# A graph layer on one core: the preamble in another order

## Chip, cores, metric

One core of a Trainium2 chip runs the whole kernel. The metric is the device time in microseconds of one execution; lower is better.

## The reference, cut to what matters

6250 nodes with 256 features, 100000 edges sorted by destination. The rows are normalized, pass through a graph attention layer (8 heads of 32) and a linear attention, both of which are added to the input, and then through a routed two-expert network. Only the first line below lies in the part that the change touches, with what the attention layer needs of it.

```
xn = layernorm(x)                              # preamble: statistics, power -1/2, normalize
h = xn @ W;  a_src, a_dst = h . att_src, h . att_dst   # preamble: "project", 272 columns
e = leaky_relu(a_src[src] + a_dst[dst])        # from here on: main loop, edge by edge
out = segment_sum(softmax_by_dst(e) * h[src], dst)
x = x + out + bias + linear_attention(xn)
x = x + two_expert_ffn(layernorm(x))
```

## The kernel before, in words

The nodes are 49 tiles of 128 rows (the last one is short). The kernel is written engine by engine, each with its own list in program order and semaphores between them; there is no scheduler, so the order in the source is the order on the engine.

**Preamble.** SP loads x in the groups of `LOADS`: four of 4 tiles, four of 8, and the last tile (`load_x`, L433 to L435). For each group, VectorE makes `statistics` (L1276, L1279, L1281), Pool raises variance plus epsilon to the power -1/2 (`deviation`, L584), and VectorE applies it (`normalize`, L1287). TensorE then turns two tiles at a time (`turn`, L963) and multiplies each tile by W and by two columns a head that give the attention scores (`project`, L971). ScalarE copies the turned tiles (L735) and the products (`h_out`, L743) out of PSUM. The products stand in a ring of 16 tiles, from which SP stores the table of node rows in DRAM, four tiles at a time (`store_table`, L485, 13 stores), and Pool keeps the scores (`keep`, L615). The two columns a head of W come from `headatt` (L1328, VectorE, which waits for the 256 attention numbers, `att_in`) and eight small matmuls (L1006).

Between these lie the tables of the main loop. A step is a lot of 512 edges against a block of 128 destinations. `last_destinations`, `moved_steps` and `tiles_of_steps` (VectorE L1293, L1298 to L1302, L1306 to L1309) with `count_blocks` and `sum_moved` (TensorE L977, L981 to L984) find which lot belongs to which block; `tables_of_steps` (L1313 to L1321) writes the three tables of addresses from banks 4 and 7 of PSUM. `turn_srcs` (L992) turns the 100000 source indices into the same two banks, after the tables have been made, and VectorE casts them into `srci` (L1350, L1351, semaphore `srci_made`). Pool's `row_gathers` (L619) fetch the destinations of the lots, and VectorE makes `dlb` of them (L1354, `dlb_made`). Pool also splits two biases in three bf16 parts (`in_parts`, L606 to L609) and copies the identity into the operand of a later matmul (`eyes`, L623).

**What SP does at the end of the preamble, in this order:** the 11th table store, two copies of indices (`stage`, L488, which wait for `srci_made`), the store of `dlb` (L498, which waits for `dlb_made`), the 12th and the 13th table store, and the last store of xn.

**Main loop.** Pool gathers 128 node rows at a time from the table (L668, four for a lot, 782 in all) into four lot buffers. It begins when all table stores have landed, the last scores are kept and the first indices are there, and waits for a free lot buffer afterwards. TensorE, VectorE and ScalarE weigh and sum the rows, with the linear attention put in between. After that come the second normalization, the routing and the two experts, which the change doesn't touch.

Of the kernel before, what the change touches and what calls it, by code (L numbers as in the profile page):

```python
# [43 lines left out]
NT = -(-N // P)  # L44
# [32 lines left out]
LOADS = [(4 * g, 4) for g in range(4)] + [(16 + 8 * g, 8) for g in range(4)] + [(NT - 1, 1)]  # L77
# [15 lines left out]
def gps_layer(nc, x, src, dst, gW, g_as, g_ad, g_bias, wq, bq, wk, bk, wv, bv, wo, bo, Wr, br, W1, b1, W2, b2,  # L93
              gamma, beta, out, table, src_pad, dst_pad, asrc_tab, smax_tab, xn_d, xa_d, dst_rows, spread):
    with ExitStack() as ctx:
# [332 lines left out]
        def _(sp):  # L428
# [10 lines left out]
            with nc.allow_non_contiguous_dma(reason="256 numbers"):  # L439
                for k, w in enumerate((g_as, g_ad)):  # L440
                    sp.dma_start(attc[:, k, :], w.rearrange("(m h) f -> (h f) m", m=C)).then_inc(att_in, 16)
            load_x(1)
            load_x(2)
            with nc.allow_non_contiguous_dma(reason="the last destination of each lot of edges"):
                sp.dma_start(ld_i, dst[0:WHOLE * QUAD * P].rearrange("(t e) -> e t", e=QUAD * P)[QUAD * P - 1:QUAD * P, :]).then_inc(ld, 16)
            load_x(3)
            load_x(4)
            def pad(k, a, b, done):
# [10 lines left out]
            for g in range(5, len(LOADS)):  # L459
                load_x(g)  # L460
# [97 lines left out]
        def _(pool):  # L558
# [29 lines left out]
            link(pool.iota(place[:], [[0, 1]], base=0, channel_multiplier=1, allow_small_or_imprecise_dtypes=True))  # L588
            link(pool.iota(bnum, [[0, 1]], base=1, channel_multiplier=1, allow_small_or_imprecise_dtypes=True))
            link(pool.iota(bthr, [[0, 1]], base=P, channel_multiplier=P, allow_small_or_imprecise_dtypes=True))  # L590
            deviation(1)
            link(pool.iota(step1, [[1, KW], [0, QUAD]], base=0, channel_multiplier=0, allow_small_or_imprecise_dtypes=True))
            link(pool.iota(kcol, [[P, SC]], base=0, channel_multiplier=1, allow_small_or_imprecise_dtypes=True))
            deviation(2)
            link(pool.iota(iota_f[:], [[1, P]], base=0, channel_multiplier=0, allow_small_or_imprecise_dtypes=True))
# [29 lines left out]
            deviation(3)  # L625
# [4 lines left out]
            deviation(4)  # L630
# [3 lines left out]
            deviation(5)  # L634
            pool.wait_ge(wts, 16 * WEIGHTS)
            in_parts(bks, bk_parts)
            keep(2)
# [5 lines left out]
            deviation(6)  # L643
            pool.wait_ge(setup_dve, 8)
            pool.wait_ge(padded, 32)
            keep(4)
            row_gathers(range(0, 4))
            deviation(7)
            keep(5)
            row_gathers(range(4, SC))  # L650
            deviation(8)
            for g in range(6, QUADS):
                keep(g)
                eyes(7 * (g - 5), 7 * (g - 4))
            keep(QUADS)
# [74 lines left out]
        def _(act):  # L730
# [21 lines left out]

            act.wait_ge(wg_turned, 1)
# [200 lines left out]
        def _(pe):  # L954
# [55 lines left out]
            for r in range(PAIRS + 1):  # L1010
# [9 lines left out]
                if r == 20:  # L1020
# [238 lines left out]
        def _(dve):  # L1259
# [63 lines left out]
            statistics(0)  # L1323
            dve.wait_ge(const, 4)
# [5 lines left out]
            normalize(0)  # L1330
# [372 lines left out]
```

## Time and profile before

| | us |
|---|---|
| median of 3 runs | 1492.22 (1489.18 to 1492.83) |
| the profiled execution | 1490.49 |
| its span, first to last instruction | 1488.6 |
| first gather of the main loop in it | 83.22 |
| last gather of the main loop in it | 1067.3 |

In the profiled execution the time outside the span is 1.9 us. All positions below are microseconds from the span's start. TensorE is busy for 85% of the span, VectorE for 65%, Pool for 63%, ScalarE for 34%.

### The profile page before, as it was taken

What the parts mean: (1) busy time and instruction counts of PE and PEld (TensorE: products, weight loads), DVE (VectorE), ACT (ScalarE), POOL (GpSimd) and SP (SyncE); (2) the same over time, 40 slices, a digit from 0 to 9 for tenths busy, and PEclk for the clock granted to TensorE, in tenths of its full rate; (3) what the DMA queues carried; (4) which work ended last, traced back from release to release, by engine and by line L of the source; (5) the groups of instructions that cost most, each with busy time, mean ns of one, the idle gap of its engine ahead of it and who ended that gap; (6) DMA issues with size and microseconds to landing.
All of it is one profiled execution on the core that took longest, in us unless ns stands there. A gap on an engine that the chain in (4) does not pass through costs nothing.

```text
span 1488.6 us, 26979 instructions
## 1 busy us (share of the span) xinstructions
PE 1270.8 (85%) x5880; PEld 935.8 (63%) x5881; DVE 962.8 (65%) x2596; ACT 500.6 (34%) x1443; POOL 933.7 (63%) x1048
## 2 busy tenths in 40 slices
PE   7957777777888877989889889999867999999997
PEld 5735555555666656767667677777624666666765
DVE  6765556656666766877888888888895342342342
ACT  3633223323333333433334334334346112112111
POOL 4767777777777776777777777777583342232331
PEclk9979999999999999999999999999989999999999
DMA  9855556666656655656666566666402000000000
GB/s 280 303 154 148 148 149 152 151 151 151 154 155 154 160 152 122 166 151 157 155 158 155 159 155 165 153 160 168 108 1 64 14 25 18 16 23 18 18 25 18
DMA packets 128189, 183.43 MB, mean 123 GB/s; under 512 B 29347, under 2 KB 102964, under 8 KB 128116
## 3 DMA queue, kind: packets, MB, share of 16 engines
q0 software_dynamic: 37792, 106.28, 27.8%
q10 hardware_dynamic: 48444, 44.82, 12.5%
q1 hardware_dynamic: 41912, 31.87, 6.9%
q8 instruction: 15, 0.25, 0.1%
q14 instruction: 26, 0.21, 0.0%
HBM read 162.78 MB, written 20.51 MB: 123 GB/s over the span
## 4 chain that ended last, share of the span: by engine, by line
PE 41%; POOL 15%; DMA 15%; issue 14%; DVE 11%; DVEq 2%; ACT 1%; SPq 1%; POOLq 0%; ACTq 0%
DMA work<-table,idx 14%; POOL work L668 14%; PE bank L1240 11%; PE bank L1058 11%; PE bank L1250 6%; PE joint L1250 6%; PE bank L1140 2%; PE bank L1112 2%; DVE held L1430 1%; DVE held L1287 1%; PE joint L1048 1%; DVE work L1559 1%; DVE held L1552 1%; DVE work L1423 1%; DVE work L1276 1%
## 5 line engine op out<-in xcount | busy, mean ns | idle before, releaser
L668 POOL DMA_INDIRECT work<-table,idx x782 | 742.7, 950 | 246.2 <-issue 223.9
L1058 PE MATMUL bank<-work 128*128 128x264 f32 x1952 | 512.8, 408 | 57.9 <-DVE held L1430 55.7
L1058 PEld LDWEIGHTS bank<-work 128*128 128x128 f32 x1952 | 376.2, 199 | 147.6 <-issue 68.8
L1423 DVE TENSOR_TENSOR work<-work,bank 128x1024 f32<-128x1024 f32 x244 | 297.2, 1218 | 16.7 <-ACT bank L787 7.4
L785 ACT ACTIVATE work<-work 128x32 f32<-128x32 f32 x244 | 55.9, 229 | 620.0 <-DVE work L1416 614.9
L1048 PE MATMUL joint<-parts,work 128*128 x976 | 118.9, 246 | 101.0 <-ACT work L779 99.4
L1048 PEld LDWEIGHTS joint<-parts,work 128*128 128x128 bf16 x976 | 76.6, 100 | 172.3 <-issue 156.8
L1240 PE MATMUL bank<-held,work 128*128 (+1 forms) x416 | 170.6, 568 | 0.7 <-DVE work L1629 0.7
L945 ACT ACTIVATE work<-bank,work 128x512 f32<-128x512 f32 (+1 forms) x104 | 68.7, 661 | 267.0 <-PE bank L1240 266.5
L1412 DVE TENSOR_TENSOR work<-work,bank 128x32 f32<-128x32 f32 x244 | 45.5, 186 | 151.3 <-SPq L511 139.9
L715 POOL TENSOR_TENSOR work<-work,half 128x1 f32<-128x1 f32 x49 | 35.3, 721 | 172.0 <-DVE work L1657 168.3
L779 ACT COPY work<-joint 128x512 f32<-128x512 f32 x244 | 138.0, 566 | 9.0 <-DVE bank L1407 9.0
L1430 DVE TENSOR_TENSOR held<-held,bank 128x264 f32 x244 | 103.7, 425 | 56.4 <-PE bank L1058 38.3
L1240 PEld LDWEIGHTS bank<-held,work 128*128 128x128 f32 x416 | 76.5, 190 | 87.6 <-issue 86.9
L1650 DVE TENSOR_TENSOR work<-joint,work 128x256 f32<-128x256 f32 x25 | 10.6, 425 | 161.2 <-PE joint L1250 161.1
L1402 DVE TENSOR_SCALAR work<-work,place 128x512 bf16<-128x512 bf16 x244 | 89.3, 367 | 0.0
L1407 DVE TENSOR_REDUCE bank<-joint 128x64 f32<-128x192 f32 x244 | 87.8, 360 | 2.4 <-PE joint L1048 2.4
L1250 PE MATMUL joint<-work 128*128 128x256 f32 (+1 forms) x400 | 88.8, 378 | 0.0
L1250 PEld LDWEIGHTS joint<-work 128*128 128x128 f32 (+1 forms) x400 | 75.3, 188 | 16.3 <-issue 5.7
L1250 PE MATMUL bank<-work 128*128 128x256 f32 x384 | 85.1, 378 | 0.0
L709 POOL TENSOR_TENSOR work<-work 128x256 f32<-128x256 f32 x49 | 35.7, 729 | 78.4 <-DVE work L1642 78.4
L1250 PEld LDWEIGHTS bank<-work 128*128 128x128 f32 x384 | 72.6, 189 | 10.6
(228 smaller groups left out, 1494.6 us busy)
## 6 DMA issues: line engine op xcount, KB each, us to landing
work<-dst_rows ACTq DMA_DIRECT2D x244, 128.0 KB
work<-table,idx POOLq DMA_INDIRECT x782
table<-work SPq DMA_DIRECT2D x12, 528.0 KB, 5.2
xn_d<-held SPq DMA_DIRECT2D x6, 1024.0 KB, 7.7
work<-xn_d ACTq DMA_DIRECT2D x24, 256.0 KB
work<-in_x_dram ACTq DMA_DIRECT2D x24, 256.0 KB
out_dram<-work SPq DMA_DIRECT2D x48, 128.0 KB, 1.7
held<-in_x_dram SPq DMA_DIRECT2D x4, 1024.0 KB, 10.4
```

What stands on the lines that cost most here:

```text
L668: pool.indirect_dma_start(out=gath[:, QUAD * j + t, :], out_offset=None, in_=table[:, :], in_offset=bass.IndirectOffsetOnAxis(ap=idx[:, BO ...
L779: act.copy(oh[j % 4], aside[:, :, PART:ASIDE]).then_inc(oh_made, 1)
L785: act.activation(ev, eu[j % 2], ACT.Relu).then_inc(eu_pos, 1)
L945: act.activation(hT[:, k, 0:n], bank[k % 4][:, 0:n], ACT.Gelu, bias=b1s[:, k:k + 1]).then_inc(hid_out, 1)
L1048: last = pe.matmul(aside[:, t, :], oht[j % 2][:, t, :], parts[:, bass.ds(b, ASIDE)], start=True, stop=True)
L1058: last = pe.matmul(bank[SUMS][:, 0:ROW], oh[j % 4][:, t, :], wgt[j % 2][:, t, :], start=(t == 0), stop=(t == QUAD - 1))
L1240: last = pe.matmul(bank[k % 4][:, 0:n], w1s[:, e, c, j * P:j * P + P], xTv[:, c, bass.ds(4 * P * g, n)], start=(c == 0), stop=(c == C - 1))
L1250: last = pe.matmul(bank[4 + t][0:min(P, n - t * P), 0:D], hT[:, k, t * P:min(t * P + P, n)], w2s[:, k, :], start=(k == 0), stop=(k == EJ - 1))
L1402: dve.tensor_scalar(oht[j % 2], dlr[:, QUAD * (j % 4):QUAD * (j % 4) + QUAD, :], place[:], None, ALU.is_equal).then_inc(oht_made, 1)
L1407: dve.tensor_reduce(ads_bank(j), of, AX_X, ALU.add).then_inc(ads_made, 1)
L1423: dve.tensor_mul(w, h, p_bank(j).unsqueeze(3).broadcast_to([P, QUAD, HEADS, FH])).then_inc(weighed, 1)
L1430: dve.tensor_add(sums, sums, bank[SUMS][:, 0:ROW]).then_inc(added, 1)
```

## The change

Eight edits, all in the preamble:

- the first load of 4 tiles becomes two of 2, so there are ten groups instead of nine; what belonged to group g belongs to g + 1, for g from 1 on;
- SP doesn't load the attention vectors; ScalarE issues these two transfers at the start of its own list;
- Pool raises the second group directly behind its first small constants, and writes `step1` (a constant of 1024 columns) behind group 2, which are the same tiles as before;
- Pool splits the first bias (`in_parts(bks, ...)`) before it raises tiles 24 to 31, not behind that;
- Pool raises tiles 40 to 47 and 48 before the second half of the row gathers; the copies of the identity all come in one run, ahead of the last four `keep`s;
- VectorE makes `headatt` behind `normalize(0)`;
- VectorE makes the statistics of the last tile ahead of the normalization of tiles 40 to 47, and `tables_of_steps` after all normalizing;
- TensorE turns the source indices after pair 23 of tiles, not after pair 20.

```diff
-LOADS = [(4 * g, 4) for g in range(4)] + [(16 + 8 * g, 8) for g in range(4)] + [(NT - 1, 1)]
+LOADS = [(0, 2), (2, 2)] + [(4 * g, 4) for g in range(1, 4)] + [(16 + 8 * g, 8) for g in range(4)] + [(NT - 1, 1)]
...
             load_x(0)
             sp.dma_start(wg[:, :, 0:D], gW.rearrange("(c p) f -> p c f", p=P)).then_inc(wg_in, 16)
-            with nc.allow_non_contiguous_dma(reason="256 numbers"):
-                for k, w in enumerate((g_as, g_ad)):
-                    sp.dma_start(attc[:, k, :], w.rearrange("(m h) f -> (h f) m", m=C)).then_inc(att_in, 16)
...
             deviation(0)
             link(pool.memset(zeros[:], 0.0))
             link(pool.iota(place[:], [[0, 1]], base=0, channel_multiplier=1, allow_small_or_imprecise_dtypes=True))
+            deviation(1)
...
-            deviation(1)
-            link(pool.iota(step1, [[1, KW], [0, QUAD]], base=0, channel_multiplier=0, allow_small_or_imprecise_dtypes=True))
             link(pool.iota(kcol, [[P, SC]], base=0, channel_multiplier=1, allow_small_or_imprecise_dtypes=True))
             deviation(2)
+            link(pool.iota(step1, [[1, KW], [0, QUAD]], base=0, channel_multiplier=0, allow_small_or_imprecise_dtypes=True))
+            deviation(3)
...
             pool.tensor_copy(srcs_f, srcs_i).then_inc(srcs_cast, 1)
-            deviation(5)
             pool.wait_ge(wts, 16 * WEIGHTS)
             in_parts(bks, bk_parts)
+            deviation(6)
             keep(2)
...
             eyes(0, 7)
-            deviation(6)
+            deviation(7)
+            keep(4)
+            keep(5)
             pool.wait_ge(setup_dve, 8)
             pool.wait_ge(padded, 32)
-            keep(4)
             row_gathers(range(0, 4))
-            deviation(7)
-            keep(5)
+            keep(6)
+            deviation(8)
+            deviation(9)
+            keep(7)
             row_gathers(range(4, SC))
-            deviation(8)
-            for g in range(6, QUADS):
+            keep(8)
+            for k in range(1, EYES):
+                eyes(7 * k, 7 * k + 7)
+            for g in range(9, QUADS + 1):
                 keep(g)
-                eyes(7 * (g - 5), 7 * (g - 4))
-            keep(QUADS)
...
+            with nc.allow_non_contiguous_dma(reason="256 numbers"):
+                for k, w in enumerate((g_as, g_ad)):
+                    act.dma_start(attc[:, k, :], w.rearrange("(m h) f -> (h f) m", m=C)).then_inc(att_in, 16)
             act.wait_ge(wg_turned, 1)
...
-                if r == 20:
+                if r == 23:
                     turn_srcs()
...
             statistics(0)
+            normalize(0)
             dve.wait_ge(const, 4)
             dve.wait_ge(att_in, 32)
...
-            normalize(0)
-            for g in range(1, 4):
+            for g in range(1, 5):
                 statistics(g)
                 normalize(g)
...
             tiles_of_steps()
-            normalize(6)
+            normalize(7)
+            statistics(8)
+            statistics(9)
+            normalize(8)
+            normalize(9)
             tables_of_steps()
-            for g in range(7, len(LOADS)):
-                statistics(g)
-                normalize(g)
```

TensorE at the end of the preamble. Before, L963 turns tiles, L971 projects and L992 turns the source indices (the last L971 row is tiles 47 and 48):

```order
L963 MATMUL bank<-ident,held 128x128 x4
L992 MATMUL joint<-ident,work 128x128 x4
L992 MATMUL bank<-ident,work 128x128 x2
L992 MATMUL bank<-ident,work 128x16
L971 MATMUL joint<-wg,held 128x272 x2
L971 MATMUL bank<-wg,held 128x272 x2
L963 MATMUL bank<-ident,held 128x128 x4
L971 MATMUL bank<-wg,held 128x272 x4
L963 MATMUL bank<-ident,held 128x128 x2
L971 MATMUL joint<-wg,held 128x272 x2
L971 MATMUL bank<-wg,held 128x272 x4
```

Now, with L968, L976 and L997 for the same three:

```order
L968 MATMUL bank<-ident,held 128x128 x4
L976 MATMUL bank<-wg,held 128x272 x4
L968 MATMUL bank<-ident,held 128x128 x2
L976 MATMUL joint<-wg,held 128x272 x2
L976 MATMUL bank<-wg,held 128x272 x2
L997 MATMUL joint<-ident,work 128x128 x4
L997 MATMUL bank<-ident,work 128x128 x2
L997 MATMUL bank<-ident,work 128x16
L976 MATMUL bank<-wg,held 128x272 x2
```

The turning of the indices moved from three pairs ahead of the last tile to directly ahead of the last tile.

SP at the same place after the change, where the order is that of before (L483 are the table stores, the last one of one tile, L486 the indices, L496 `dlb`):

```order
L483 DMA table<-work 128x4x264 [waits table_stored0,ht_out]
L486 DMA idx<-srci 128x16 [waits srci_made]
L486 DMA idx<-srci 128x16
L496 DMA dst_rows<-work 128x8x128 [waits dlb_made]
L483 DMA table<-work 128x4x264 [waits table_stored1,ht_out]
L483 DMA table<-work 128x264 [waits table_stored0,ht_out]
L476 DMA xn_d<-held 128x256 [waits xn_stored0,xn_made]
```

Nothing moved here: the last two table stores stand behind the indices and `dlb`.

## Rows read from the trace of the kernel before

**Rows 1.** One line of the kernel (the gathers): duration ns min/median/max; idle before, us, times

```profile
L668 POOL DMA_INDIRECT work<-table,idx x782: 942/946/1316, 83.2 to 1067.3; - x196
  issue: 223.9, 735
  SPq L509: 18.4, 46
```

**Rows 2.** Chain of waits in order of time: start us, us, what

```profile
0.70 3.62 DMA held<-in_x_dram
...
78.98 3.41 DMA table<-work
```

**Rows 3.** Timeline of SP, 73 to 84 us: start us, us, engine line, operation, count

```profile
76.26 1.20 SPq L488 DMA_DIRECT2D idx<-srci  x2
77.50 0.59 SPq L498 DMA_DIRECT2D dst_rows<-work  x1
78.19 1.19 SPq L485 DMA_DIRECT2D table<-work  x2
```

**Rows 4.** Timeline of VectorE, 64 to 80 us

```profile
69.89 5.40 DVE L1287 TENSOR_SCALAR held<-held,work 128x256 f32<-128x256 f32 x1 [2.28 <-POOL work L584]
75.21 0.68 DVE L1350 CAST srci<-joint 128x512 int32<-128x512 f32 x1
...
76.16 1.21 DVE L1354 TENSOR_TENSOR work<-work 128x1024 bf16<-128x1024 int32 x1
79.39 1.11 DVE L1360 TENSOR_REDUCE work<-aa 128x8 f32<-128x392 f32 x1 [2.03 <-POOL aa L615]
```

**Rows 5.** Timeline of TensorE, 57 to 80 us

```profile
59.69 1.08 PE L971 MATMUL joint<-wg,held 128*128 128x272 f32 x4
...
61.96 2.00 PE L971 MATMUL bank<-wg,held 128*128 128x272 f32 x8
64.90 0.66 PE L963 MATMUL bank<-ident,held 128*128 128x128 f32 x4 [0.94 <-DVE held L1287]
65.39 1.08 PE L971 MATMUL joint<-wg,held 128*128 128x272 f32 x4
...
70.85 1.18 PE L971 MATMUL joint<-wg,held 128*128 128x272 f32 x4
...
73.22 2.00 PE L971 MATMUL bank<-wg,held 128*128 128x272 f32 x8
...
75.62 1.08 PE L971 MATMUL joint<-wg,held 128*128 128x272 f32 x4
```

**Rows 6.** Timeline of Pool and VectorE, 6 to 17 us

```profile
6.53 1.03 POOL L584 TENSOR_TENSOR work<-work,half 128x4 f32<-128x4 f32 x1 [2.40 <-DVE work L1281]
8.27 0.63 DVE L1328 TENSOR_SCALAR work<-kbmask,work 128x8 f32<-128x8 f32 x4 [1.90 <-POOL work L589]
8.81 1.38 DVE L1287 TENSOR_SCALAR held<-held,work 128x256 f32<-128x256 f32 x4
...
13.32 3.31 DVE L1287 TENSOR_SCALAR held<-held,work 128x256 f32<-128x256 f32 x4 [1.20 <-POOL work L584]
```

**Rows 7.** Timelines of Pool, TensorE's loads and VectorE, 38 to 59 us (PEld: loads of weights)

```profile
38.52 1.95 POOL L584 TENSOR_TENSOR work<-work,half 128x8 f32<-128x8 f32 x1 [5.99 <-DVE work L1281]
40.10 0.59 POOL L606 CAST work<-work 65x256 bf16<-65x256 f32 x1
40.48 0.08 PEld L981 LDWEIGHTS joint<-work,ones 48*1 48x1 f32 x2 [0.20 <-DVE work L1302]
40.58 4.08 DVE L1287 TENSOR_SCALAR held<-held,work 128x256 f32<-128x256 f32 x8 [0.15 <-POOL work L584]
44.57 0.24 POOL L615 COPY aa<-work 128x64 f32<-128x64 f32 x1
...
55.39 0.60 DVE L1313 SCALAR_TENSOR_TENSOR work<-joint,work 1x256 f32<-1x256 f32 x1
...
58.27 0.41 DVE L1321 TENSOR_SCALAR brow_aa<-joint 1x256 int32<-1x256 f32 x1
```

More of the change, by code:

```diff
@@ L438, in _ @@
             sp.dma_start(wg[:, :, 0:D], gW.rearrange("(c p) f -> p c f", p=P)).then_inc(wg_in, 16)
-            with nc.allow_non_contiguous_dma(reason="256 numbers"):
-                for k, w in enumerate((g_as, g_ad)):
-                    sp.dma_start(attc[:, k, :], w.rearrange("(m h) f -> (h f) m", m=C)).then_inc(att_in, 16)
             load_x(1)
             load_x(2)
+            load_x(3)
             with nc.allow_non_contiguous_dma(reason="the last destination of each lot of edges"):
                 sp.dma_start(ld_i, dst[0:WHOLE * QUAD * P].rearrange("(t e) -> e t", e=QUAD * P)[QUAD * P - 1:QUAD * P, :]).then_inc(ld, 16)
-            load_x(3)
             load_x(4)
+            load_x(5)
             def pad(k, a, b, done):
@@ L458, in _ @@
             sp.dma_start(srcs_i[rows:rows + 1, SRC - 1, 0:EDGES % P], src[EDGES // P * P:EDGES].rearrange("(p e) -> p e", p=1)).then_inc(srcs_in, 16)
-            for g in range(5, len(LOADS)):
+            for g in range(6, len(LOADS)):
                 load_x(g)
@@ L623, in eyes @@
                 pool.tensor_copy(partv[:, a:b, PART:ASIDE], ident[:].unsqueeze(1).broadcast_to([P, b - a, P])).then_inc(eyes_made, 1)
-            deviation(3)
+            deviation(4)
             keep(0)
@@ L629, in _ @@
             link(pool.memset(bsum_parts[:], 0.0))
-            deviation(4)
+            deviation(5)
             keep(1)
@@ L1329, in _ @@
             last.then_inc(headatt_made, 1)
-            normalize(0)
-            for g in range(1, 4):
+            for g in range(1, 5):
                 statistics(g)
                 normalize(g)
-            statistics(4)
+            statistics(5)
             last_destinations()
-            normalize(4)
-            statistics(5)
-            moved_steps()
             normalize(5)
             statistics(6)
+            moved_steps()
+            normalize(6)
+            statistics(7)
             tiles_of_steps()
-            normalize(6)
+            normalize(7)
[3 more added lines that the diff above has]
+            normalize(9)
             tables_of_steps()
-            for g in range(7, len(LOADS)):
-                statistics(g)
-                normalize(g)
             dve.wait_ge(srcs_turned, 1)
```

## The prediction

> **What bounds the kernel now.** I read first where the preamble hands over to the main loop. The row of the gathers [rows 1] runs from 83.2 to 1067.3 us: 782 gathers of 0.946 us, each behind about 0.30 us of issue (223.9 over 735), and only 18.4 us in which Pool waits for a free lot buffer. 782 times 1.25 is 977 of the 984 us. So Pool's gathers pace the main loop nearly from end to end, and what comes after waits for the last one. A preamble that lets the first gather start x us sooner moves the end by about x us; nothing else that the change touches lies behind 83 us.
>
> What lets the first gather go? In the chain of waits [rows 2] it is the landing of the last table store, issued at 78.98, 3.41 us on its way, landed at 82.39; the first gather follows 0.83 us later, at 83.22. Its data, the projection of tile 48, was ready when it was issued; SP had just finished the indices, `dlb` and the 12th table store [rows 3]. Behind that stands TensorE, which projects a pair of tiles in 2.27 us (59.69 to 61.96 in [rows 5]), with two gaps near the end: 65.39 - 61.96 = 3.43 us for a pair, 1.16 over, where it waits for the normalizing of tile 41 (the 0.94 in the row between), and 75.62 - 73.22 = 2.40 us, where the turn is of one tile only and some 2.05 would do, 0.35 over. The second is the normalizing of the last tile: one tile needs 0.35 us (1.38 for four at 8.81 [rows 6]) and took 5.40 [rows 4], as Pool's identity copies ran beside it.
>
> **The change part by part**, in the order of time, each as a shift of the first gather.
>
> *The first rows.* 512 KB landed 3.62 us after their issue [rows 2]. For 256 KB the bounds are half of that, 1.81, and 3.62; I take 3.5, near the upper one, since the last table store with 132 KB still took 3.41 [rows 2]. So VectorE starts at 4.2, not 4.32. The Trainium skill, page "DMA: Bandwidth & Descriptors", section "Anatomy of one DMA", gives about 2.0 us plus bytes over 436 GB/s, an estimate of 2.6 us here; the sum would be 0.9 us lower by it. It is not what the 132 KB in this trace did. From there, for two tiles: statistics and hand-over 1.35, a little over half of the 2.2 that four took from the landing at 4.32 to the power at 6.53 [rows 2, 6]; the power 0.75, between half and all of the 1.03 for four; two tiles normalized in 0.7, and 0.1 to start them: 2.9. `headatt` 0.55 (8.27 to 8.81). The second two tiles 2.9 again, and 0.2 for Pool's small constants beside them. 4.2 + 2.9 + 0.55 + 2.9 + 0.2 = 10.75, where tiles 4 to 7 came up at 10.2 (8.81 + 1.38). What is saved, the wait for the attention vectors (VectorE could have gone on at 7.65, behind the power's end at 7.56, and did at 8.27), is spent on a second round to Pool. Nothing changes behind that: `step1` still follows the power of tiles 4 to 7, and their normalizing, 3.31 us at 13.32 where 1.38 would do, is held up by it as before. TensorE starts on tile 0 some 2 us sooner, then has no tile 4: this buys nothing. Bounds: -1.2 (landing after 1.81, attention vectors there) to +1.1; I take **+0.5**.
>
> *The first bias ahead of the power.* These Pool copies, 40.10 to 44.57, 4.5 us [rows 7], now fall into the 5.99 us in which Pool stood idle before the power at 38.52 [rows 7]. They run beside the normalizing of tiles 16 to 23. The same copies beside eight other tiles made 4.08 us of 2.76 (twice 1.38), at 40.58 [rows 6, 7], so 1.3 us for a whole overlap and nothing for none. That delay reaches TensorE: `sum_moved` waits for VectorE's `moved_steps` (0.20 us at 40.48 [rows 7]), with no slack. I take a third: **+0.4**, bounds 0 and 1.3.
>
> *Powers first, step tables last.* Nine short instructions of tables, 55.39 to 58.68, 3.3 us [rows 7], leave VectorE's way ahead of tiles 40 to 48, and Pool has done 4.5 us of its copies earlier. Tiles 40 and 41, which TensorE awaited until 64.90, are then normalized some 3 us sooner or more, where 1.16 would do. The last tile comes with them, and no longer beside the identity copies. Both of TensorE's gaps close: **-1.5** (1.16 + 0.35). The copies and the last `keep`s have slack: TensorE is slower. The step tables' new place costs nothing: VectorE has nothing to do between the last normalizing and the turned indices at 77. If that cover went they would cost up to their 3.3 us.
>
> *The source indices late.* On TensorE they cost 0.92 us (65.39 to 70.85 is 5.46, less 4.54 for two pairs), before as after. The pair of tiles 46 and 47 thus starts at 75.62 + 0.5 + 0.4 - 1.5 - 0.92 = 74.1 and its matmuls leave TensorE at 75.95 (1.84 of the 2.27 are the two projections); indices turned at 76.9. Then everything that SP has queued ahead of the last store starts from there. VectorE casts them: 76.26 - 75.21 = 1.05 [rows 3, 4], so SP issues two copies of indices at 78.05, 1.20 us; `dlb` is ready at 76.9 + 0.1 + 0.95 + 1.21 = 79.2; its store goes out at 79.3 for 0.59; the 12th table store at 79.9 for 0.6 (half of 1.19, [rows 3]); the 13th at 80.5. Tile 48, projected at 76.9 to 77.8 and copied by ScalarE, would have been ready at 78.4. Before, the casts began at 75.21, since the indices had been turned at 70.9, and SP stood ready for the last tile. So SP, in order, holds the last store back by **+2.1**. It lands at 80.5 + 3.4 = 83.9 and the gathers start at 83.9 + 0.83 = 84.8, 1.6 us later than 83.2. VectorE's own chain of maxima starts at the end of `dlb`, 79.2, where it was 79.39 [rows 4]: no loss there.
>
> *Sum:* +0.5 + 0.4 - 1.5 + 2.1 = +1.5, with roundings 1.6. Against the profiled execution's 1490.49 that is 1492.1. This execution lay 1.7 us below the median of the runs, 1492.22, so the forecast as a median is 1493.8. A measurement of this kernel can tell from no change about 0.3%, 4.5 us: this is **no change that can be measured**.
>
> **The rivals.**
>
> *The early start comes through.* If the first rows land at the lower bound (-1.2) and the copies of the bias don't meet the normalizing, while SP's store waits as computed: -1.2 + 0 - 1.5 + 2.1 = -0.6, 1491.6. For it: nothing ahead of the 256 KB in the queues. Against: 3.41 us for 132 KB [rows 2].
>
> *SP is not in the way.* If the small issues take 0.40 us, as the 13th store's did (from 78.98 [rows 2] to 79.38, the end of the two in [rows 3]), rather than 0.6, the four in front of it take 1.6 instead of 2.4 us and +2.1 becomes +1.3; with the early start too, -1.2 + 0 - 1.5 + 1.3 = -1.4, 1490.8. More than 4.5 us faster would need both, and another 3 us from a wait that I see nowhere: the preamble's TensorE is busy throughout.
>
> *Pool locks VectorE out (the slow side).* The place is the normalizing of tiles 16 to 23, near 32 us. If the bias copies leave VectorE no gap, it stands still until they end, as at 69.89, where one tile took 5.40 us beside back-to-back copies [rows 4]. It would end up to 4.5 us later, near 39, and `sum_moved`, which has no slack, some 4 us later: +1.6 - 0.4 + 4.0 = +5.2, 1497.4, slower by over 0.3%. It decides from 3.3 us of lockout on. Against it: the very same copies at 40.10 held the normalizing up by 1.3 us only, as they wait on each other between. The Trainium skill, page "SBUF — State Buffer", section "Who interferes with whom", says that VectorE in a two-port mode and Pool exclude each other, whoever comes first keeps the port for its instruction, and the other fully blocks. By that rule 4.5 us of copies could cost 4.5 us; the row at 40.58 bears out a part, the row at 69.89 all of it.
>
> *The weights land late.* Pool now waits for them ahead of the power of tiles 24 to 31. The trace tells only that they were there at 40.10. If they landed at 40, the power would come at 44.5 to 46.1, tile 25 would be normalized by 47.2, and TensorE, which turned it at 45.6, would lose 1.6 us: +2.8, 1495.0. Against it: at 40.10 Pool began them the moment the power let go of it, so they had most likely been there for some time.
>
> *The start is absorbed.* If one of the 46 waits for a lot buffer [rows 1] stems from something that the first gather does not move, the shift is lost there: 1492.2.
>
> **How the numbers follow.** The forecast has a chance of 0.46, the early start 0.15, SP out of the way 0.1, the lockout 0.05, late weights 0.08, absorption 0.1, and something outside these 0.06, as likely faster as slower. All but the lockout and the rest stay within 4.5 us of 1492.22. Faster by over 0.3% gets 0.07: half of the rest, 0.03, and 0.04 of the two fast cases, which the runs' own spread (3.0 below the median) can carry across. Slower gets 0.07: 0.03 of the rest and 0.04 of the lockout. Within 0.3% stays 0.86. The range takes in the cases from 1490.8 to 1495.0 with some 2 us of that spread on either side: 1488.8 to 1497.2.
>
> **What would show it.** Tiles 4 to 7 come up on VectorE within 1 us of 10.1; `step1` still stands beside their normalizing; no wait of TensorE for VectorE behind 50 us; the pair of tiles 46 and 47 starts near 74; SP's last two table stores follow `dlb` without a pause, the last one over 1.5 us behind ScalarE's copy of tile 48; the first gather starts at 84 to 85.5. I am wrong if the first gather starts before 82, if its time is not the landing of the last table store, or if the gathers from first to last take other than about 984 us.

## The result, and the profile after

| | kernel before | changed kernel |
|---|---|---|
| median, measured side by side, 13 runs each | 1490.68 (1487.45 to 1492.83) | 1496.45 (1493.44 to 1500.05) |
| ratio, 95% interval | | 1.0034 [1.0024, 1.0044] |
| the profiled execution, and its span | 1490.49, 1488.6 | 1497.62, 1495.4 |
| first and last gather in it | 83.2, 1067.3 | 86.9, 1072.6 |

The change makes the kernel slower by 0.34%, 5 to 6 us. The median lies in the range, but the change lies just across the 0.3% that I had set as the bound of "no change" (the interval, 0.24 to 0.44%, holds both sides of it), and on the side to which I gave 0.07. My sum said 1.6 us later.

The prediction put the whole effect into the first gather (one line of the changed kernel, columns as in [rows 1]):

```profile
L670 POOL DMA_INDIRECT work<-table,idx x782: 942/949/1315, 86.9 to 1072.6; - x196
  issue: 225.0, 738
```

It starts at 86.9, 3.7 us later than in [rows 1], where I said 84.8. From there Pool paces the loop as before. From first to last gather are 985.7 us (984.1 before), behind the last 422.8 (421.3). These last two differences are not the change: two more profiles of the kernel before, below, have 985.4 and 984.8, 424.1 and 424.6.

What released the first gather? Chain of waits of the changed kernel, 76 to 90 us: start us, us, what.

```profile
77.95 0.44 PE joint L997 x4
...
78.87 0.69 DVE srci L1356
...
79.94 0.55 SPq L486
...
81.87 0.53 SPq L483
...
82.49 3.61 DMA table<-work
...
86.92 0.97 POOL work L670
```

Before, the chain behind the last store led to the projections. Now it leads through SP's queue: indices turned, cast, two copies of indices, the store of `dlb` (L496), the 12th table store (L483), and only then the 13th at 82.49, which lands 3.61 us later. This is the queue that the prediction worked out. SP's own timeline shows it without a pause, where [rows 3] began at 76.26:

```profile
79.94 1.20 SPq L486 DMA_DIRECT2D idx<-srci  x2
81.18 0.59 SPq L496 DMA_DIRECT2D dst_rows<-work  x1
81.87 1.19 SPq L483 DMA_DIRECT2D table<-work  x2
```

From the start of the pair 46 and 47 to the first gather are 10.97 us; before 7.60 (75.62 to 83.22), forecast 10.7. So this half stands. The other half doesn't: that pair should have started at 74.1. Timeline of TensorE in the changed kernel:

```profile
30.22 0.50 PE L982 MATMUL joint<-work,ones 1*48 1x195 f32 x2 [1.47 <-DVE work L1298]
30.65 2.82 PE L976 MATMUL bank<-wg,held 128*128 128x272 f32 x8
33.28 1.12 PE L968 MATMUL bank<-ident,held 128*128 128x128 f32 x4
34.19 1.63 PE L976 MATMUL joint<-wg,held 128*128 128x272 f32 x4
35.66 1.08 PE L976 MATMUL bank<-wg,held 128*128 128x272 f32 x4
...
41.65 1.06 PE L986 MATMUL joint<-work,ones 48*1 48x256 f32 x2
...
42.97 1.94 PE L989 MATMUL bank<-ones,work 48*128 48x1 f32 x16
44.84 3.35 PE L976 MATMUL bank<-wg,held 128*128 128x272 f32 x8
47.99 1.06 PE L968 MATMUL bank<-ident,held 128*128 128x128 f32 x4
48.85 1.14 PE L976 MATMUL joint<-wg,held 128*128 128x272 f32 x4
...
73.46 0.60 PE L968 MATMUL bank<-ident,held 128*128 128x128 f32 x4
...
75.73 0.38 PE L968 MATMUL bank<-ident,held 128*128 128x128 f32 x2
75.95 1.08 PE L976 MATMUL joint<-wg,held 128*128 128x272 f32 x4
```

At the end the pairs follow each other every 2.27 us without any wait for VectorE: both gaps of [rows 5] are closed, as forecast. But compare the groups of 8 projections: 2.00 us in [rows 5], here 2.82 at 30.65 and 3.35 at 44.84, and turns of 1.12 and 1.06 instead of 0.60, with the same shapes and counts. Windows of 30 to 36 and 42 to 50 us tell why (stretch; us; busy time of PE, PEld, DVE, ACT, POOL; then the granted clock, DMA share, GB/s):

```profile
30.00:36.00 6.00, 5.78 (x20) 4.25 (x21) 4.26 (x10) 1.50 (x4) 4.76 (x8) 0.72 0.69 187
...
42.00:50.00 8.00, 8.00 (x37) 6.18 (x36) 7.86 (x29) 4.22 (x8) 5.28 (x12) 0.79 1.08 372
```

TensorE's granted clock was 0.72 and 0.79 of full speed on average; in the profile of before it was 1.00 in both. Taken by single microseconds it was 0.50, the level of 1.2 instead of 2.4 GHz, from 32 to 35 us and from 46 to 48 us. It fell twice: during the projections at 30.65, behind 1.47 us in which TensorE had waited for the last destinations, and during those at 44.84, behind the sixteen one-column products of `sum_moved` and without any wait ahead. The first makes 1.8 us: 30.65 to 35.66 is 5.01, where the same work at full clock takes 3.2 (1.84, 0.44 and 0.92). Of these 1.8 us only 1.0 is lost against an execution without the fall, as TensorE waits for VectorE there instead: the same stretch takes 4.05 us in a later profile of the changed kernel, `a2_after` (30.80 to 34.85). The second makes 1.64: from the one-column products to the projections of the next but one pair, 42.97 to 48.85, are 5.88 us, where a later profile of the kernel before with the full clock, `b3_before`, has 4.24 (40.80 to 45.04).

### The profile page after: what moved, and what is told of

Its sections match the earlier page's. It is cut to its first block, busy times and chain, and to the rows that moved or that the text cites. A ratio compares the mean times of both kernels' runs of the same rounds, so it can differ in the third digit from the quotient of the medians.

```text
span 1495.4 us, 26983 instructions
## 1 busy us (share of the span) xinstructions
PE 1280.0 (86%) x5880; PEld 942.1 (63%) x5881; DVE 959.1 (64%) x2597; ACT 501.2 (34%) x1443; POOL 936.0 (63%) x1049
## 4 chain that ended last, share of the span: by engine, by line
PE 44%; POOL 16%; issue 14%; DMA 13%; DVE 9%; DVEq 2%; SPq 1%; ACT 0%; POOLq 0%; ACTq 0%
POOL work L670 16%; DMA work<-table,idx 13%; PE bank L1063 11%; PE bank L1245 11%; PE joint L1255 6%; PE bank L1255 6%; PE bank L1145 2%; PE bank L1117 2%; PE bank L976 2%; DVE held L1436 1%; PE joint L1053 1%; DVE work L1565 1%; DVE held L1558 1%; DVE work L1429 1%; DVE work L1408 1%
```

## The experiments

Twelve more runs follow: nine new kernels, the changed kernel once more (`a2_after`) and the kernel before twice more (`b2_before`, `b3_before`). Every profile is one execution; "first gather" is read from it, the ratio to the kernel before from the timed runs beside it. The 13th is the last table store. Where the indices are turned after pair 23, the pair 46 and 47 starts 0.92 us sooner by that alone, and tile 48 doesn't.

| kernel | ratio [95%] | first gather | pair 46/47 | 13th store: issue, to landing | clock 30-36, 42-50 |
|---|---|---|---|---|---|
| before, as predicted from | | 83.2 | 75.62 | 78.98, 3.41 | 1.00, 1.00 |
| `b2_before` | single run | 82.9 | 76.21 | 79.57, 2.51 | 1.00, 0.57 |
| `b3_before` | single run | 82.2 | 74.60 | 77.96, 3.40 | 1.00, 1.00 |
| changed | 1.0034 [1.0024, 1.0044] | 86.9 | 75.95 | 82.49, 3.61 | 0.72, 0.79 |
| `a2_after` | 1.0037 [1.0022, 1.0052] | 88.6 | 77.50 | 84.04, 3.75 | 1.00, 0.59 |
| `e1_turn20` | 1.0019 [1.0008, 1.0030] | 85.6 | 76.81 | 80.17, 4.64 | 0.72, 0.79 |
| `e2_first_four` | 1.0038 [1.0025, 1.0051] | 87.6 | 75.86 | 82.40, 4.35 | 1.00, 0.79 |
| `e3_bias_behind` | 1.0038 [1.0021, 1.0056] | 86.9 | 75.91 | 82.46, 3.58 | 0.72, 0.79 |
| `e4_before_turn23` | 1.0028 [1.0014, 1.0043] | 85.3 | 74.45 | 80.95, 3.55 | 1.00, 0.79 |
| `e5_wide` | 1.0014 [1.0002, 1.0027] | 87.0 | 76.07 | 82.61, 3.60 | 0.72, 0.79 |
| `e6_late_only` | 1.0012 [1.0000, 1.0025] | 83.4 | 76.17 | 79.5, 3.0 | 1.00, 0.79 |
| `e7_late_wide` | 1.0029 [1.0018, 1.0040] | 81.9 | 75.19 | 78.55, 2.54 | 1.00, 1.00 |
| `e8_att_sp` | 1.0021 [1.0012, 1.0031] | 87.0 | 75.90 | 82.47, 3.68 | 1.00, 0.57 |
| `e9_late_att_sp` | 0.9992 [0.9982, 1.0003] | 81.7 | 74.92 | 78.29, 2.58 | 1.00, 0.79 |

The gather phase is 982.5 to 985.7 us long in all of them and what follows it 421.3 to 425.4.

### The order on SP, undone and alone

`e1_turn20` is the changed kernel with the source indices turned after pair 20 again:

```diff
-                if r == 23:
+                if r == 20:
                     turn_srcs()
```

> The changed kernel with the source indices turned after pair 20 again. Theory SP: in the changed kernel 2.5 us of the 3.7 by which the first gather is late (86.9 against 83.2 us) come from SP holding the last table store back until the indices and dlb are issued. Then the first gather starts near 84.4 us and the median falls by 2 to 3 us. Theory clock: the loss lies in two stretches (30 to 36 and 44 to 50 us) where TensorE was granted 0.81, 0.62 and 0.72 of its clock instead of 1.00, which this edit, behind 65 us, does not touch; if that were all, the first gather would stay at 86 to 87 us. Both can hold: then 84.4 us, and the two stretches stay slow.

`e4_before_turn23` is the opposite, the kernel before with this edit of the change alone:

```diff
-                if r == 20:
+                if r == 23:
                     turn_srcs()
```

> The kernel before with one edit, the source indices turned after pair 23 instead of 20. Theory SP: TensorE reaches pair 23 about 0.9 us sooner, the casts, indices, dlb and two table stores follow in SP's order, and the first gather is 1.5 to 2.5 us later than 83.2, at 84.7 to 85.7, the median up by as much. Rival: SP had slack, since the casts before also waited until 75.2 for the last tile's normalizing; then under 0.7 us. No slow stretch of TensorE's clock ahead of 80 us by either.

Timeline of SP in `e4_before_turn23`:

```profile
78.36 1.20 SPq L488 DMA_DIRECT2D idx<-srci  x2
79.61 0.59 SPq L498 DMA_DIRECT2D dst_rows<-work  x1
80.30 1.19 SPq L485 DMA_DIRECT2D table<-work  x2
```

and its chain of waits, the last store and the first gather:

```profile
80.95 3.55 DMA table<-work
...
85.33 1.04 POOL work L668
```

The pair 46 and 47 starts earlier than in any profile of before, 74.45, since the indices no longer stand ahead of it; the first gather starts 2.5 us later than the mean of the three profiles of before (82.8). In these three the last store goes out 3.36 us behind the start of the pair. Here, with the 0.92 us of the indices in between, that would be 78.73; it goes out at 80.95, so SP holds it back by 2.2 us. Ratio 1.0028 [1.0014, 1.0043]: this edit alone makes a large part of the change's loss. Undone, the ratio falls from 1.0034 and 1.0037 to 1.0019 [1.0008, 1.0030], by about a half of the loss; the intervals allow both. In the one profile of `e1_turn20` the last store goes out at 80.17, again 3.36 us behind the pair, on ScalarE's copy of tile 48 and no longer on SP's other work, but its landing took 4.64 us, the longest of all, so that the first gather, 85.6, shows 1.3 us of the 2.1 that this order was forecast to cost.

### The first rows and the bias

`e2_first_four` takes the first four tiles in one load again (with what hangs on the number of groups):

```diff
-LOADS = [(0, 2), (2, 2)] + [(4 * g, 4) for g in range(1, 4)] + [(16 + 8 * g, 8) for g in range(4)] + [(NT - 1, 1)]
+LOADS = [(4 * g, 4) for g in range(4)] + [(16 + 8 * g, 8) for g in range(4)] + [(NT - 1, 1)]
```

> The changed kernel with the first load of four tiles undivided, one statistics and one power for it, all else as changed. Theory front: the early start of TensorE and its gap of over 1 us before 16 us make the later fall of the clock, so both slow stretches go and the first gather comes 1.5 to 3 us sooner, near 84.5 us. Theory bias: the fall at 44 to 50 us comes from what is around sum_moved, later by 1 us through the bias copies; then at most the first stretch (30 to 36 us) goes, and the first gather stays within 1 us of 86.9, since moved_steps is late all the same.

`e3_bias_behind` splits the first bias behind the power of tiles 24 to 31, as before:

```diff
             pool.tensor_copy(srcs_f, srcs_i).then_inc(srcs_cast, 1)
+            deviation(6)
             pool.wait_ge(wts, 16 * WEIGHTS)
             in_parts(bks, bk_parts)
-            deviation(6)
```

> The changed kernel with the first bias split behind the power of tiles 24 to 31, as in the kernel before. Theory bias: the normalizing of tiles 16 to 23 takes 3.35 us again instead of 4.09, moved_steps ends near 40.6; if the second slow stretch hangs on that, it goes and the first gather comes about 2 us sooner. Theory front: both slow stretches stay, TensorE is late by itself at sum_moved, and the first gather stays within 0.5 us of 86.9.

Neither changes the time: 1.0038 both, first gathers at 87.6 (of which 0.7 is a longer landing) and 86.9. With the undivided load the statistics of tiles 4 to 7 start at 10.44, in the changed kernel at 10.34: dividing it gains next to nothing. The bias has its local effect. Timeline of VectorE, normalizing of tiles 16 to 23 and the last of `moved_steps`, in the changed kernel:

```profile
31.81 4.09 DVE L1292 TENSOR_SCALAR held<-held,work 128x256 f32<-128x256 f32 x8 [1.74 <-POOL work L582]
...
40.66 0.74 DVE L1307 TENSOR_SCALAR work<-work 48x1024 f32<-48x1024 f32 x1
```

and in `e3_bias_behind`:

```profile
31.80 3.35 DVE L1292 TENSOR_SCALAR held<-held,work 128x256 f32<-128x256 f32 x8 [1.73 <-POOL work L582]
...
39.91 0.74 DVE L1307 TENSOR_SCALAR work<-work 48x1024 f32<-48x1024 f32 x1
```

VectorE is 0.75 us sooner at `moved_steps`, but `sum_moved` starts at 41.61 instead of 41.65. TensorE itself was late by then, through the first fall of its clock, and the two delays lay side by side. Taking one away left the other.

### The clock, looked for in the kernel before

`b2_before` is the kernel before, unchanged, profiled again.

> The kernel before once more, for a second profile. In its first profile TensorE kept the full clock through the whole preamble; the four kernels of the first round, one of them the kernel before with one edit behind 65 us, all showed 0.50 of the clock for 3 to 4 us, from about 1 us behind the sixteen one-column matmuls of sum_moved. Theory change: the kernel before stays at 1.00 there. Theory chance: the fall belongs to both kernels and comes in some executions, and this profile may show it, with the first gather near 85 us instead of 83.2.

Windows of 42 to 50 us in `b2_before`, and then its TensorE timeline (L971 projects, L963 turns):

```profile
42.00:50.00 8.00, 8.00 (x26) 6.35 (x26) 5.90 (x24) 4.38 (x8) 7.10 (x16) 0.57 1.05 361
```

```profile
40.58 2.21 PE L984 MATMUL bank<-ones,work 48*128 48x1 f32 x16
42.72 4.00 PE L971 MATMUL bank<-wg,held 128*128 128x272 f32 x8
46.51 1.06 PE L963 MATMUL bank<-ident,held 128*128 128x128 f32 x4
...
49.98 0.60 PE L963 MATMUL bank<-ident,held 128*128 128x128 f32 x4
...
65.89 0.60 PE L963 MATMUL bank<-ident,held 128*128 128x128 f32 x4
```

The same fall, longer, in the unchanged kernel. It costs 3.32 us: from the one-column products to the turn at 49.98 are 9.40 us, in `b3_before` 6.08. Yet the pair 46 and 47 starts only 1.61 us behind that of `b3_before`, which kept its clock. The products had started 0.22 us sooner; the other 1.5 us need another account. The wait for tile 41, 0.94 in [rows 5], is gone (the turn at 65.89 has none ahead of it), and that for the last tile too: that much of the lost time went into the gaps. (The first gather, 82.9, comes only 0.7 us behind that of `b3_before`, since the last store landed 0.9 us faster.) So the change did not bring this fall. It took away the slack that had absorbed a part of it.

`a2_after`, the changed kernel again and timed, shows a fall that costs as much, without that slack.

> The changed kernel once more, for a second profile and a second comparison. Theory: the loss ahead of the first gather is the same in every execution, so the first gather comes at 86.5 to 87.5 again; its clock falls both near 31 and near 45 us. The ratio to the kernel before is 1.003 to 1.004 again. Rival: 86.9 was one draw, and another profile shows under 85.5.

Its TensorE timeline:

```profile
41.60 1.06 PE L986 MATMUL joint<-work,ones 48*1 48x256 f32 x2 [0.69 <-DVE work L1307]
...
42.92 3.20 PE L989 MATMUL bank<-ones,work 48*128 48x1 f32 x16
46.05 4.00 PE L976 MATMUL bank<-wg,held 128*128 128x272 f32 x8
...
50.45 1.08 PE L976 MATMUL joint<-wg,held 128*128 128x272 f32 x4
```

From 42.92 to 50.45 are 7.53 us, 3.29 more than 4.24; the forecast's 74.1 and 3.3 make 77.4, and the pair 46 and 47 starts at 77.50. Here the first fall is absent, and still `sum_moved` starts at 41.60, not sooner than 41.65: TensorE waits 0.69 us for `moved_steps` instead. So the first fall and VectorE's delay cost the same time, once. The timed runs repeat the result, 1.0037 [1.0022, 1.0052].

`b3_before` is a third profile of the kernel before.

> The kernel before, a third profile. In the second the clock fell for 6 us behind sum_moved, in the first not. Theory: the fall comes in most executions (it was there in eight of ten profiles of all kernels); the first gather is at 82.9 to 83.3 with it or without, since TensorE's wait for tile 41 and for the last tile takes up what the fall costs.

It kept the full clock in both stretches, and its first gather, 82.2, is 1.0 us earlier than in the profile that I predicted from. So is everything from 9 us on, and the reason stands at the start. VectorE waits there for the two attention vectors. In the profile that I predicted from the second of them took 5.9 us to land and the wait ended at 8.27 [rows 6] (the row names Pool's L589, which in `b2_before` starts only at 8.09, a microsecond after the wait is over); in `b2_before` and `b3_before` it took 4.7 and 4.9 us, and VectorE went on at 7.04 and 7.26. Timeline of VectorE in `b2_before`, where L1276 at 8.87 are the statistics of tiles 4 to 7:

```profile
7.04 0.71 DVE L1328 TENSOR_SCALAR work<-kbmask,work 128x8 f32<-128x8 f32 x4 [0.79 <-DMA work<-in_L_gnn_att_dst_dram]
...
8.87 1.40 DVE L1276 BATCH_NORM_STATS2 work<-held 128x6 f32<-128x256 f32 x4
```

The one-column products follow at 41.80, 40.58 and 40.80 in the three profiles of the kernel before. I had predicted from the latest of them.

### What makes it fall?

`e5_wide` makes the last eight products of `sum_moved`, which are the sixteen one-column rows of the timelines, 64 columns wide (each column the same number) and reads every 64th column:

```diff
-                    last = pe.matmul(bank[7][:, c:c + 1], moved[:, c * P:c * P + P], ones[0:NB, 0:1], start=True, stop=True)
+                    last = pe.matmul(bank[7][:, 64 * c:64 * c + 64], moved[:, c * P:c * P + P], ones[0:NB, 0:64], start=True, stop=True)
```

> The changed kernel with the eight products of sum_moved that give one column each made 64 columns wide (all the same number; VectorE reads every 64th). Theory clock: the one-column matmuls are what TensorE does before its clock falls at 44 to 48 us; wide ones keep it at 1.00 there, and the first gather comes 1.5 to 2 us sooner than 86.9, the median 1.5 to 2 us below the changed kernel's. Rival: the fall has another cause (the wait, the transfers), stays, and the time with it.

The clock is 0.72 and 0.79 all the same, the eight projections behind take 3.48 us: the clock falls without the narrow products, so they are not what it takes. The first gather stays at 87.0, but the ratio is 1.0014 [1.0002, 1.0027], below that of the changed kernel, and I can't say why.

`e7_late_wide` is `e6_late_only`, of the next section, with the same wide products and with `count_blocks` two pairs later:

```diff
-                if r == 5:
+                if r == 7:
                     count_blocks()
```

> The kernel of the late part alone, with the wide products in sum_moved and count_blocks two pairs later (after pair 7, so that TensorE doesn't wait 1.5 us for the last destinations). Theory: no fall of the clock anywhere ahead of 78 us, both late gaps closed, first gather at 81 to 82 us, median 1 to 2.5 us below the kernel before. Rival: the clock falls all the same; then as the late part alone.

Its one profile keeps the full clock, and so shows what the late part is worth without a fall. TensorE from the start of `sum_moved` to the pair 46 and 47:

```profile
41.51 1.06 PE L984 MATMUL joint<-work,ones 48*1 48x256 f32 x2
...
75.19 1.08 PE L974 MATMUL joint<-wg,held 128*128 128x272 f32 x4
```

These are 33.68 us, and 35.13 in `b3_before` (39.47 to 74.60): 1.45 us gained, forecast 1.5. The first gather, 81.9, is early. The time is not: 1.0029 [1.0018, 1.0040] of 7 runs. With 425.4 us this profile has the longest part behind the last gather. The granted clock averaged over the whole execution, which is recorded for each timed run, gives a hint: mean 0.9563 over its runs, 0.9596 over the 25 runs of the kernel before beside them. Within a kernel, a mean clock lower by 0.01 went with 2 to 4 us more in most of them (lines fitted through their runs). That makes about 1 us of its 4; the rest is open.

### The late part alone, and who loads the attention vectors

`e6_late_only` keeps of the change only its late part (powers first, copies of the identity and step tables last) and ScalarE's loads; the first load is of four tiles, the bias is split behind the power, the indices are turned after pair 20 (shown against the changed kernel):

```diff
-LOADS = [(0, 2), (2, 2)] + [(4 * g, 4) for g in range(1, 4)] + [(16 + 8 * g, 8) for g in range(4)] + [(NT - 1, 1)]
+LOADS = [(4 * g, 4) for g in range(4)] + [(16 + 8 * g, 8) for g in range(4)] + [(NT - 1, 1)]
...
+            deviation(5)
             pool.wait_ge(wts, 16 * WEIGHTS)
             in_parts(bks, bk_parts)
-            deviation(6)
...
-                if r == 23:
+                if r == 20:
                     turn_srcs()
```

> Only the late part of the change, with the attention vectors loaded by ScalarE: first load undivided, bias behind the power, source indices after pair 20, but powers ahead of the second row gathers and step tables last. Theory: both late gaps of TensorE close (1.5 us) and SP is not in the way, so that without a fall of the clock the first gather comes at 81.5 to 82; with the one behind sum_moved at 83.3 to 84. Median -1.5 to 0 us against the kernel before. Rival: the late part itself costs something, then over 84.5.

It gives 1.0012 [1.0000, 1.0025], first gather at 83.4. The late part was forecast to gain 1.5 us, and gains nothing here. In its profile the clock fell, but it did in most. What differs from the kernel before is the start: VectorE begins on the first rows at 5.40 us, where they had landed at 4.32 [rows 2]. That makes the loads by ScalarE the suspect.

`e8_att_sp` is the changed kernel, `e9_late_att_sp` is `e6_late_only`, each with the attention vectors loaded by SP, behind W:

```diff
             sp.dma_start(wg[:, :, 0:D], gW.rearrange("(c p) f -> p c f", p=P)).then_inc(wg_in, 16)
+            with nc.allow_non_contiguous_dma(reason="256 numbers"):
+                for k, w in enumerate((g_as, g_ad)):
+                    sp.dma_start(attc[:, k, :], w.rearrange("(m h) f -> (h f) m", m=C)).then_inc(att_in, 16)
...
-            with nc.allow_non_contiguous_dma(reason="256 numbers"):
-                for k, w in enumerate((g_as, g_ad)):
-                    act.dma_start(attc[:, k, :], w.rearrange("(m h) f -> (h f) m", m=C)).then_inc(att_in, 16)
```

> The changed kernel with the attention vectors loaded by SP behind W, as before. Theory: ScalarE's two transfers, issued at the same time as the first rows, hold these up: in three profiles with them 512 KB landed at 5.3 us, in three without at 4.2 to 4.3. Here the first 256 KB then land at 3.1 to 3.4 instead of 4.2, W at 5.1 instead of 6.15. VectorE waits for the attention vectors until 7 or 8 us instead, so that at most 0.5 us of it reaches tile 4 and the first gather: 86.4 to 87.2, median as the changed kernel. Rival: the first rows' landing is set by something else, and stays at 4.2.

> The late part of the change alone (powers ahead, step tables last), all else as before, the attention vectors with SP too. Theory: first rows land at 4.2 instead of 5.3, tile 4 comes up 0.3 to 1.5 us sooner than in the late part with ScalarE's transfers (10.49), and the first gather at 82 to 83 us with a fall of the clock, 81 to 82 without; median 0.5 to 2 us below the kernel before. Rival: TensorE's late gaps only took up what the fall of the clock costs, so closing them gains nothing when the clock falls: first gather 82.9 to 83.4, ratio 1.000.

Chain of waits, the start of the changed kernel:

```profile
0.70 3.51 DMA held<-in_x_dram
```

of `e8_att_sp`:

```profile
0.70 2.56 DMA held<-in_x_dram
```

and of `e9_late_att_sp`:

```profile
0.70 3.48 DMA held<-in_x_dram
```

Two transfers of 256 numbers each, issued by ScalarE at 0.72 and 1.24 us, hold up SP's first load by 0.95 us when it has 256 KB (3.51 less 2.56), and by 1.2 us when it has 512 KB (VectorE starts at 5.40 in `e6_late_only` and at 4.21 in `e9_late_att_sp`). All profiles agree: 256 KB land in 3.43 to 3.66 us in the five with ScalarE's transfers, and VectorE starts on 512 KB at 5.35 to 5.41 in the three with them and at 4.21 to 4.43 in the five without. SP issues the same two transfers later, at 1.73 and 2.24 us in `e8_att_sp`; whether the other queue or the earlier issue does it was not separated. W lands later too: TensorE begins with it at 6.17 in the changed kernel and at 4.34 in `e8_att_sp`.

In `e8_att_sp` the statistics of tiles 4 to 7 start at 9.39, 0.95 us sooner than in the changed kernel, but the long fall of the clock (0.57) and SP's queue stand behind them: first gather 87.0, ratio 1.0021 [1.0012, 1.0031]. In `e9_late_att_sp` SP is not in the way, and the fall of the clock is the shorter one (0.79). Chain of waits at its handover:

```profile
76.00 1.85 PE bank L974 x8
...
77.88 0.39 ACT work L746
...
78.29 2.58 DMA table<-work
...
81.67 0.97 POOL work L671
```

The first gather starts at 81.7, the earliest of all, 1.7 us before `e6_late_only`; 0.4 of that is a shorter landing. Against `b3_before`, at 82.2, the landing (2.58 against 3.40) makes all of the lead: the pair 46 and 47 starts 0.3 us later, after a fall of the clock that `b3_before` didn't have. The ratio is 0.9992 [0.9982, 1.0003]: the best version found, 1489.26 us against 1491.83 beside it by the medians, but its interval still holds 1.

## Why the prediction was right in part and wrong in sum

**What bounds the kernel: held.** Pool's wait ahead of the first gather ends with the landing of a table store in all 14 profiles, and the gather phase kept its length. The effect of the change is the shift of the first gather, 3.7 us, and in the profiled pair 3.4 us more that other profiles of the kernel before show as well. (In `e6_late_only` the chain that ended last runs through VectorE's maxima at 80 us, not through the first gather.)

**The late order on TensorE and Pool: held.** No wait for VectorE behind 50 us; the gaps of 1.16 and 0.35 us closed, and without a fall of the clock that is worth 1.45 us. The lockout did not come: the bias copies ran from 33.67 to 37.9, some 2.0 us of them beside the normalizing (31.81 to 35.90), and made it 4.09 us long, not 3.35. The Trainium skill, page "SBUF — State Buffer", section "Who interferes with whom", says that VectorE, in a two-port mode, and Pool exclude each other for an instruction at a time. If the normalizing runs in that mode, 2.0 us of copies could cost up to 2.0 us by this rule; the trace shows 0.74. The weights were there in time too: Pool's wait for them ended at 33.67, ahead of the power. Nor was the start absorbed.

**SP's order: held.** Forecast were +2.1 us, and 10.7 us from the pair 46 and 47 to the first gather; measured were 2.2 us at the store for the edit alone (2.5 us at the first gather, with the landing), and 10.97 us.

**The first failed step: "the pair of tiles 46 and 47 thus starts at ... 74.1".** Every duration in that line was taken from one profile at full clock, and TensorE's clock was costed at nothing. It started at 75.95, and at 77.50 in the second profile. From `sum_moved` to that pair I had 41.4 to 74.1, 32.7 us; measured were 34.3 (41.65 to 75.95) and 35.9. The difference, 1.6 and 3.2, is the fall of the clock near 45 us; without one, `e7_late_wide` has 33.68, or 32.76 less the 0.92 us of the indices, and that is the forecast. I had also read the two gaps as time to be won, -1.5. They were the slack behind a stretch whose length varies from execution to execution: of the 14 profiles of all kernels 11 show the fall between 42 and 50 us, one of three of the kernel before among them. In `b2_before`, the execution of the kernel before that has the long fall, there is no gap left to be closed, and the late part could win nothing.

**The second failed step: the attention vectors' queue.** I counted their move to ScalarE as a wait saved at 8.27 and nothing else. It holds up the first load by 0.95 us. The landing was right by number, 3.51 against 3.5, and that was luck: I took it from a store with 132 KB that took as long. The Trainium skill, page "DMA: Bandwidth & Descriptors", section "Anatomy of one DMA", has its 2.0 us plus bytes over 436 GB/s from transfers that Pool issues; for this one, from SP, it gives an estimate of 2.6 us. `e8_att_sp`, with ScalarE's transfers out of the way, shows 2.56, so the trace agrees there, and the changed kernel's 3.51 does not.

The wait to be saved was itself mis-sized, as it was over 1 us longer in the one profile that I read than in the two others. The statistics of tiles 4 to 7 start at 10.10, 8.87 and 9.10 in the three profiles of the kernel before, and at 10.34 and 10.49 in the two of the changed kernel: 1.1 us later by the means, where I had forecast 0.5 and the profile that I predicted from shows 0.24. And the rival of the early start had no place: with SP loading, two small loads have these statistics at 9.39 (`e8_att_sp`) and one large load at 9.29 (`e9_late_att_sp`), neither sooner than 8.87.

**The bias, mis-sized.** +0.4 taken, +0.74 measured at VectorE. It did not add to the first gather where TensorE was late beside it; in `a2_after` TensorE waits 0.69 us for `moved_steps`, and the 0.74 can be all of that, which was not tested there.

**The sum.** For the first gather: 84.8 forecast, 86.9 measured; 0.25 up to `sum_moved`, 1.6 from the clock, 0.3 behind the pair. That compares with the one late profile of before. By the means of the profiles, three of the kernel before and two of the changed kernel, the first gather moved from 82.8 to 87.8, by 5.0 us, and the ratios 1.0034 and 1.0037 are 5.1 and 5.5 us: by its size the shift of the first gather accounts for the whole effect. Its terms, again by the means:

| | forecast | measured |
|---|---|---|
| up to the start of `sum_moved` (39.7 to 41.6) | +0.9 | +1.9 |
| from there to the pair 46 and 47, without the indices | -1.5 | +0.3 |
| SP holds the last store back | +2.1 | +2.3 |
| its landing (3.11 to 3.68) | 0 | +0.6 |

In the second line the falls of the clock cost 2.5 us on average (1.64 and 3.29), against 1.1 in the kernel before (0, 3.32 and 0), and the gaps, there in two of its three profiles, give back 1.0. With so few profiles the table is rough, and its lines are rounded.

That the median, 1496.45, lies in the range is in part luck. I had set the range around 1493.8, from a median of 1492.22 in 3 runs; in the 13 runs beside the changed kernel it was 1490.68. The change was forecast as +1.6 us and measured as +5.8, and the upper end of the range stood only 5.0 above 1492.22.

**Which edits do it.** SP's order is a large part, by `e4_before_turn23` and `e1_turn20`. ScalarE's loads are another: with SP loading, the late part alone goes from 1.0012 to 0.9992. For the changed kernel the same edit gives 1.0021 against 1.0034 and 1.0037, which the intervals don't tell apart for certain.

**Open.** What makes the clock fall near 31 and near 45 us. The first fall appears in four profiles, all of them kernels with two small loads and ScalarE's transfers (changed, `e1_turn20`, `e3_bias_behind`, `e5_wide`), but not in `a2_after`, which is the same kernel; the second in nearly all. The second was still there, in one profile each, with the front undivided, the bias in its old place, the products wide, or the vectors loaded by SP. `e7_late_wide`, where it was absent, also moved `count_blocks`; as three of 14 profiles have no fall there, one profile shows nothing of that edit. Open too are the times of `e5_wide` and `e7_late_wide`, which their first gathers don't explain.

## What to carry to other kernels

When work is moved behind an earlier due time, follow what it feeds into an in-order queue: the indices, moved behind pair 23, let three pairs go 0.92 us sooner but not the last tile, and cost 2.2 us at SP, as everything queued ahead of the last store then started late. A gap on a busy engine is not all gain: profile the kernel before several times and see whether the gap is always there, since it may be what absorbs a stretch that varies. The same goes for the waits that a forecast starts from: here the one profile of before was 1.0 us late from 9 us on. And a small transfer on an idle queue is not free while the first large load is under way.

## What the hardware showed that I had not expected

- TensorE's granted clock in the same stretch, 42 to 50 us, was 1.00, 0.57 and 1.00 in three executions of the kernel before, though TensorE was busy for all 8 us of it each time; in the changed kernel 0.79 and 0.59.
- With two transfers of 256 numbers each issued from ScalarE's queue at 0.72 and 1.24 us, a 256 KB load on SP's queue took 3.51 us; with the same two issued by SP at 1.73 and 2.24 us it took 2.56.
- The last table store, 132 KB, took 2.51 to 4.64 us from issue to landing in these profiles, a spread as large as most effects studied here.
